# Four graph layers on one core: a block transposition relayed through DRAM, as four writes and one read instead of one write and four reads

### What does this kernel compute?

```python
x = _layernorm(x + _L0_gnn_ref(x, W, a, beta, adj))        # attention over adj, softmax, elu
x = _layernorm(x + _L1_gnn_ref(x, adj, Wq, Wk, Wv))        # masked relations, row norm
x = _layernorm(x + _L2_gnn_ref(x, adj, weight, bias))      # normalised adjacency
x = _layernorm(x + _L3_gnn_ref(x, adj, adj, w3, u3, ...))  # gated update, T = 3 steps:
#   a = adj @ h;  z, r = sigmoid(...);  hv = tanh(lin(a) + lin(r * h));  h = (1-z)*h + z*hv
```

### Which lines change?

A relay has 2048 pieces of 32 floats (128 B) to move. Before, `spread` writes all of them with one DMA, block column by block column, and four DMAs of `fetch`, one for each group of 32 partitions, pick the pieces together as they read. Now four DMAs of `spread` write the pieces to their final order in DRAM, and one DMA of `fetch` reads rows of 512 floats (2 KB) for each of 128 partitions. The constants for the semaphores follow (64 for the writes, 80 for both, as before). No step is moved in any engine's program.

```diff
-            return [nc.dram_tensor(f"{what}_kept{b}", [16, 32 * P], F32).ap() for b in range(BG)]
+            return [nc.dram_tensor(f"{what}_kept{b}", [32, 16 * P], F32).ap() for b in range(BG)]
...
         Q = P // 32
-        SPREAD = 16
-        MOVES = SPREAD + 16 * Q
+        SPREAD = 16 * Q
+        MOVES = SPREAD + 16
         OUT_MOVES = MOVES + 16
...
             def spread(kept, src, moved):
 
-                to = kept.rearrange("c (r n) -> r c n", n=32)
-                sp.dma_start(to, flat(src).rearrange("r (c n) -> r c n", n=32)).then_inc(moved, 16)
+                to = kept.rearrange("r (c q n) -> q r c n", q=Q, n=32)
+                for q in range(Q):
+                    of = flat(src)[q * 32:q * 32 + 32, :].rearrange("r (c n) -> r c n", n=32)
+                    sp.dma_start(to[q], of).then_inc(moved, 16)
 
             def fetch(dst, kept, moved):
 
-                for j in range(Q):
-                    of = kept[4 * j:4 * j + 4, :].rearrange("c (q r n) -> r (c q) n", q=Q, n=32)
-                    to = flat(dst)[j * 32:j * 32 + 32, :].rearrange("r (c n) -> r c n", n=32)
-                    sp.dma_start(to, of).then_inc(moved, 16)
+                sp.dma_start(flat(dst), kept.rearrange("r (j n) -> j r n", j=Q)).then_inc(moved, 16)
```

### What did one profiled run look like?

The page is one execution under the profiler, slowest core; times in us unless marked ns, Lnnn a source line. Parts: engine busy times, 40 slices in busy tenths (PEclk is TensorE's granted clock), DMA queues, the critical chain, the costliest instruction groups (busy, mean ns, idle before and its releaser), DMA issues.

```text
span 1259.5 us, 29245 instructions
## 1 busy us (share of the span) xinstructions
PE 1204.4 (96%) x10043; PEld 1186.4 (94%) x10043; DVE 1103.2 (88%) x2589; ACT 878.4 (70%) x1997; POOL 449.0 (36%) x714
## 2 busy tenths in 40 slices
PE   5889999999999999999999999999999999999986
PEld 4779999999999999999999999999999999999985
DVE  6888899988989999998999999999998999987765
ACT  4667767776776777777676777777677777776654
POOL 1333334233344334334443433343433334332311
PEclk9999999999999999999999999999999999999998
DMA  4213442425443434535343453534444253443230
GB/s 150 51 35 52 84 77 51 84 52 102 79 91 58 91 58 85 92 66 100 57 83 60 92 92 57 93 59 88 70 92 84 50 100 58 80 88 51 51 68 27
DMA packets 528261, 93.03 MB, mean 74 GB/s; under 512 B 504400, under 2 KB 523344, under 8 KB 528208
## 3 DMA queue, kind: packets, MB, share of 16 engines
q1 hardware_dynamic: 528208, 92.33, 39.3%
HBM read 44.05 MB, written 39.85 MB: 67 GB/s over the span
## 4 chain that ended last, share of the span: by engine, by line
PE 70%; DVE 16%; ACT 6%; issue 4%; DMA 3%; SPq 1%; POOL 0%; ACTq 0%; DVEq 0%; POOLq 0%
PE relation L443 18%; PE gates L443 14%; PE aggregate L443 12%; PE attention L443 7%; PE gates L632 6%; PE aggregate L661 5%; PE aggregate L668 3%; PE gates L639 3%; PE aggregate L462 2%; DVE hT L1528 2%; DVE E L1371 2%; DVE E L1357 2%; DVE rhs_lo L1329 1%; DMA x_kept<-hv 1%; DVE hv L1523 1%
## 5 line engine op out<-in xcount | busy, mean ns | idle before, releaser
L443 PE MATMUL gates<-aT_hi,w_hi 128*128 128x256 f32 x768 | 218.8, 285 | 3.1 <-DVE aT_lo L1329 2.9
L443 PE MATMUL gates<-aT_lo,w_hi 128*128 128x256 f32 x768 | 214.6, 279 | 0.0
L443 PE MATMUL gates<-aT_hi,w_lo 128*128 128x256 f32 x768 | 214.3, 279 | 0.0
L1779 POOL TENSOR_TENSOR ln<-mv,minus_one 128x2 f32<-128x2 f32 x128 | 45.3, 354 | 340.5 <-DVE mv L1338 338.0
L443 PEld LDWEIGHTS gates<-aT_hi,w_hi 128*128 128x128 f32 x768 | 144.5, 188 | 4.4 <-issue 3.0
L443 PEld LDWEIGHTS gates<-aT_lo,w_hi 128*128 128x128 f32 x768 | 144.5, 188 | 0.0
L443 PEld LDWEIGHTS gates<-aT_hi,w_lo 128*128 128x128 f32 x768 | 144.3, 188 | 0.0
L1039 ACT ACTIVATE tr<-gates,br 128x256 f32<-128x256 f32 x192 | 80.3, 472 | 43.9 <-PE gates L443 43.9
L1055 ACT ACTIVATE hv<-aggregate,bh 128x256 f32<-128x256 f32 x192 | 80.5, 474 | 41.1 <-PE aggregate L668 40.7
L443 PE MATMUL aggregate<-aT_hi,w_hi 128*128 128x256 f32 x384 | 107.7, 280 | 0.0
L443 PE MATMUL aggregate<-aT_lo,w_hi 128*128 128x256 f32 x384 | 107.3, 279 | 0.0
(11 more groups left out here) (210 smaller groups left out, 4582.6 us busy)
## 6 DMA issues: line engine op xcount, KB each, us to landing
X<-in_x_dram SPq DMA_DIRECT2D x32, 256.0 KB, 2.9
XR<-XH SPq DMA_DIRECT2D x32, 256.0 KB, 3.1
out_dram<-YO SPq DMA_DIRECT2D x32, 256.0 KB, 3.4
p_kept<-E SPq DMA_DIRECT2D x30, 256.0 KB, 3.3
E<-p_kept SPq DMA_DIRECT2D x120, 64.0 KB, 2.4
x_kept<-SQ SPq DMA_DIRECT2D x30, 256.0 KB, 3.2
rel<-x_kept SPq DMA_DIRECT2D x120, 64.0 KB, 2.4
x_kept<-hv SPq DMA_DIRECT2D x30, 256.0 KB, 3.3
```

The lines of the kernel that those rows point to most:

```text
L443: mm = pe.matmul(o, l, r, start=start and j == 0, stop=stop and j == len(terms) - 1, skip_group_check=True)
L1779: pool.tensor_tensor(small[:, 2, :], means[:, :, 0], minus_one[:, :], ALU.mult).then_inc(ready, 1)
```

### How fast was the old version?

| what | before |
|---|---|
| median of 3 runs | 1263.67 us (1262.87 to 1266.18) |
| the profiled execution: its own time | 1261.35 us |
| the profiled execution: span in the trace | 1259.5 us |
| TensorE busy | 1204.4 us, 96% of the span |
| VectorE busy | 1103.2 us, 88% |
| ScalarE busy | 878.4 us, 70% |
| GpSimd busy | 449.0 us, 36% |
| DMA, share of its 16 engines' span | 39.3% |
| DMA packets | 528261, of which 504400 under 512 B |

### Faster or slower?

Run time went up by 5.9%.

| what | before | after |
|---|---|---|
| median of 3 runs | 1263.67 us | 1340.35 us (1334.58 to 1342.84) |
| ratio, 95% interval | | 1.0594 (1.0568 to 1.0620), slower |
| span in the trace | 1259.5 us | 1332.7 us |
| TensorE busy | 1204.4 us | 1221.1 us |
| DMA packets, share of 16 engines' span | 528261, 39.3% | 296421, 29.2% |

What follows compares the result with a forecast made beforehand. The prediction took TensorE to bound the steady turns, with relay waits capping the gain at 8.0 us and about 1 us of it reaching the end. The sum was 1263.67 - 1 = 1262.7 us, between 1258.5 and 1266.5.

Steps and rivals of the forecast that it cites:

- TensorE bounds the steady turns: In the steady turns TensorE is the bound, busy 198.10 of 200 us, with relays running beside it with slack.
- the change takes nothing from any compute engine: Over the whole kernel, the change was claimed to take nothing from any compute engine; no time was put on this.
- Fewer packets shorten the reads: In each relay, packets fall from 4096 to about 2176, shortening reads; DMA share should drop by a third or more.
- three more issues ahead of the turn-round delay the write: In each relay, three more issues before the last write delay its landing, so the whole relay gets little shorter.
- The waits cap the gain at 8.0 us: Over the whole span, compute engines wait 8.0 us for relayed matrices in seven waits; no more can be won.
- The way to the slower side: In the tail, four queued writes hold back another relay's read: 1268 us; chance 0.07 for slower by over 0.3%.
- the 1 us that the forecast had put down as won: In the last turns, four writes and one read bring the matrix about 1 us earlier; about 1 us reaches the end.

### Why was the prediction wrong?

The main cause of the 77 us is that the one read of the change runs on 4 of the 16 DMA engines, because its access pattern has the four groups of 32 rows as its outermost dimension. With that read alone reordered to 128 rows, all four writes kept, the kernel took 1266.9 us against 1262.9 before, where the change took 1340.4. The narrow read needs the four writes to do this harm: with the write put back to a single one and the narrow read kept, the kernel took 1279.2 us. A relay became 2.6 us longer, 1.6 us by the read and 1.0 us by the writes, and only the two together were more than the steady turns hide.

- **That TensorE bounds the steady turns, and that the change takes nothing from any compute engine: right of the kernel before, and no longer of the changed one.** A turn was 74.3 us in the kernel before. It stayed there with 1.6 us more per read (a single write and the narrow read) and with 1 us more per write phase (four writes and the four reads of before). In the changed kernel a turn was 78.2 us, and TensorE's share of the chain that ended last fell from 70% to 25%.
- **"Fewer packets shorten the reads": this step failed.** The prediction counted packets (128 of 2 KB instead of 2048 of 128 B) and took fewer to be faster, as if the read kept its 16 engines. The packets did fall, and the transfer itself went up: isolated, it lasted about 3.4 us at a quarter of the engines, where the four reads before had taken 2.4 us together, and the step that waits for an x3 read began 5.5 us after its issue, where it had been about 3.9 us. On 8 engines the same bytes took about 2.1 us, on 16 about 1.3. So the packet count was right, and fewer packets in one DMA did shorten the read at an equal number of engines: with 128 rows the number of packets of data was the same as in the change, and the reads of x1 landed after 2.9 us. What the prediction left out was the number of engines. The page "DMA: Bandwidth & Descriptors" of the Trainium skill, section "Why a DMA increments its semaphore by 16 and not by 1", states the rule by which the outermost dimension sets the engines; 4, 8 and 16 completions for an outermost dimension of 4, 8 and 128 agree with it. Read against the diff it would have told the width before any run.
- **That three more issues ahead of the turn-round delay the write, so that the relay stays about as long: right in kind.** The write phase went from 3.2 to 4.2 us. With a read on 16 engines the relay is 4.2 + 2.9 = 7.1 us, just as before. Even so 4 us were lost, and the 1 us that the forecast had put down as won did not appear.
- **"The waits cap the gain at 8.0 us" was used for one side only.** The waits for relays bounded what could be won. They said nothing of how far the relays were from being waited for, which is what a slower relay costs. The slack had an end: a relay 1.6 us longer was still hidden in the steady turns. One 2.0 us longer (two writes and the narrow read) was not, with a turn of 75.15 us, nor was one 2.6 us longer (the change), with 78.2 us. ScalarE's six waits for x1 and x3 became 57.
- **The way to the slower side had the wrong place and size.** It named the SyncE queue, with four writes to issue, holding back a read in the last turns, at 1268 us. The queue does matter: in the chain of the changed kernel SyncE's issues are 14% of the span, where they were 1%. Four writes with the read on 16 engines took 1266.9 us, near the 1268 named, but 4.5 of the 5.3 us lost in its profiled span went in the first turns. Four writes with the four reads of before took 1283.2 us, so what the writes cost depends on what is behind them.

What stays open: the two parts together cost 77 us, alone 4 and 16. The steady turns account for part of the difference, since 31.5 us of the loss are in eight turns of the loop that no part alone lengthens. Outside these turns the two together lost 41.7 us between the profiled spans, the four writes alone (with the read on 16 engines) 5.5 us and the narrow read alone (with one write) 18.1 us. Why these do not add up either is not explained. Which loop of waits then sets the 78.2 us is not settled: with two writes and the narrow read a turn was 75.15 us, near what adding up one loop gave (74.7). But with four writes and the read of p alone put on 16 engines, a turn was 79.1 us, where 75 to 76.5 had been expected, and the kernel took 1342.2 us. No kernel with the read on 16 engines and every row in its right place was run.

### What carries over to other kernels?

Before costing a DMA by its packets, write out its access pattern and look at the outermost dimension: a rearrangement that makes rows longer but puts a 4 in front gave up three quarters of the DMA engines here. In the profile an isolated transfer tells it by its small packets (4 instead of 16) and by the busy tenths that stay at 2. And where many transfers have slack behind a busy TensorE, as here, a small delay cost nothing in the steady turns and a larger one cost every turn: two changes that cost 4 and 16 us alone cost 77 together, so test such changes together as well as apart.

### What did the runs show of the hardware?

- The transfer of 256 KB from DRAM in 2 KB rows lasted 3.4 us on 4 DMA engines, 2.1 on 8 and 1.3 on 16 (medians of the isolated ones, first packet to last; the number of engines is read from the small packets). Each halving of the engines made it 1.6 times as long, not twice.
- The issue of the one read of x1 held the SyncE queue 0.57 us on 4 engines, 0.63 on 8 and 0.34 on 16 (medians); for the read of x3 it was 0.57, 0.62 and 0.51. A write of 64 KB in 512 pieces took 0.63 us to issue, one of 256 KB in 2048 pieces 0.38 us (that of h 0.63).
- The narrow reads held up what was issued behind them. In the loop, the load of x that follows a read of p landed after 2.9 us in the kernel before (median), after 5.4 us with all reads on 4 engines, and after 3.6 us with all on 16; with the read of p alone on 16 it was 3.5 us. The copy of x3 issued right behind the other read of p took 2.3 us to land in the kernel before, 6.8 us with all reads on 4 engines and 3.3 us with all on 16.
